# Last stage: odd batches summed by identity matmuls, longer runs in DRAM, word loads spread

## What was changed

There are four parts. In the last stage TensorE sums the odd batch of each pair: three FP32 matmuls with the identity add the two z blocks and `acc` in a PSUM bank, `W0` or `W1` by turns, and the statistics and ScalarE's normalisation of that batch read the bank. The bank is free again when ScalarE is through with its pair (`res_done`). VectorE takes the statistics of the odd batch first, and normalises the even batch of the last pair itself. Four neighbouring tokens now lie in one partition (token 4p + t where it was 128t + p), so that x, x1, z and the output move in runs of 2 KB where they moved in runs of 512 bytes; to fit this, ScalarE's copy of the attention output permutes columns. The shared units are placed 22 early, 5 between (one after every 12 routed units) and 5 at the end. The words that hold the experts' numbers hold 8 where they held 6, so that there are 9 and not 12, and TensorE's queue reads two of them in each of the last five early units where it read all in one place. The unit loops and the loops of the last stage are unrolled on all engines; before, only TensorE's units were.

```diff
-        EARLY = 18
-        LATE = 3
+        EARLY = 22
+        MIDS = 5
         SLOTS = 16
-        MID_SLOT = EARLY // 2 % (SLOTS // 2)
-        LATE_SLOT = (EARLY // 2 + 1) % (SLOTS // 2)
...
+        TURN = 8
+        GROUP = 12
+        UNITS = NSH + NRT
...
+        def shared_place(m):
+
+            return m // 2 % (SLOTS // 2), m % 2
+
+        def place(u):
+
+            v = u - EARLY
+            if v < 0:
+                return u, None
+            g = min(v // (GROUP + 1), MIDS)
+            p = v - g * (GROUP + 1)
+            if g < MIDS and p == GROUP:
+                return EARLY + g, None
+            n = GROUP * g + p
+            return (None, n) if n < NRT else (EARLY + MIDS + n - NRT, None)
...
-        def over_pairs(eng, body):
-
-            body(0, 0, 0)
-            body(1, 1, 0)
-            with eng.Fori(1, NPAIR // 2) as i:
-                body(2 * i, 0, i)
-                body(2 * i + 1, 1, i)
+        def over_pairs(body):
+
+            for p in range(NPAIR):
+                body(p, p % 2, p // 2)
...
-                sp.dma_start(x1_dram[bass.ds(c, 1)].rearrange("a (t p) d -> p (a t) d", p=P), x1[:, par])\
+                sp.dma_start(x1_dram[bass.ds(c, 1)].rearrange("a (p t) d -> p (a t) d", p=P), x1[:, par])\
...
-            over_rounds(sp, routed, shared)
-            sp.wait_ge(acc_done, EARLY)
-            load_shared(NB - 1, LATE_SLOT)
+            for n in range(NRT):
+                routed(n)
             for q in range(NRING):
-                sp.wait_ge(z_out[q], 2 * 16 * (ROUNDS if q < LAST_RING else ROUNDS - 1))
+                sp.wait_ge(z_out[q], 2 * 16 * len(range(q, NRT, NRING)))
 
             def load_z(b, r):
                 for k in range(2):
-                    sp.dma_start(z[:, r, k], z_dram[bass.ds(b * T + k * NTOK, T)].rearrange("(t p) d -> p t d", p=P))\
+                    sp.dma_start(z[:, r, k], z_dram[bass.ds(b * T + k * NTOK, T)].rearrange("(p t) d -> p t d", p=P))\
                         .then_inc(z_in[r], 16)
...
+            def refill(b):
+                if b % 2:
+                    sp.wait_ge(odd_full, b // 2 + 1)
+                else:
+                    sp.wait_ge(tot_done, b // 2 + 1)
+                load_z(b + ZRING, b % ZRING)
+
+            def store(b):
+                r = b % ZRING
+                if b == NB - 2:
+                    sp.wait_ge(last_done, 1)
+                else:
+                    sp.wait_ge(res_done, min(b + 1, NB - 1))
+                sp.dma_start(out[bass.ds(b, 1)].rearrange("a (p t) d -> p (a t) d", p=P), res[:, r // 2, NT * (r % 2):NT * (r % 2 + 1)])\
                     .then_inc(res_out[r], 16)
...
-            pool.iota(place_i[:, :, :], pattern=[[NTOK, 2], [P, NT]], base=0, channel_multiplier=1).then_inc(consts, 1)
+            pool.iota(place_i[:, :, :], pattern=[[NTOK, 2], [1, NT]], base=0, channel_multiplier=NT).then_inc(consts, 1)
...
-            def sum_choices(b, slot, i):
+            for n in range(NRT):
+                routed(n)
+
+            def sum_choices(p, slot, i):
                 pool.wait_ge(z_in[slot], 32 * (i + 1))
                 pool.tensor_tensor(z[:, slot, 0], z[:, slot, 0], z[:, slot, 1], ALU.add).then_inc(zsum_done, 1)
...
             def pair(p, r, i):
-                for h in range(2):
-                    sum_choices(2 * p + h, 2 * r + h, i)
-                if not (isinstance(p, int) and p == 0):
+                sum_choices(p, 2 * r, i)
+                if p > 0:
                     inv_std_pair(p - 1, 1 - r)
             pool.memset(eps8[:, :], EPS).then_inc(eps_set, 1)
-            over_pairs(pool, pair)
+            over_pairs(pair)
             inv_std_pair(NPAIR - 1, 1)
...
+            turns = []
+
+            def load_words(many):
+                for t in range(len(turns), min(len(turns) + many, PLACES // TURN)):
+                    turns.append(pe.value_load(turn_experts[0:1, t:t + 1], min_val=0, max_val=NE ** TURN - 1))
...
-            for m in range(10, EARLY - 2):
+            for m in range(10, EARLY - 5):
                 early(m)
             pe.wait_ge(table_done, 1)
-            turns = [pe.value_load(turn_experts[0:1, t:t + 1], min_val=0, max_val=NE ** TURN - 1)
-                     for t in range(PLACES // TURN)]
-            for m in (EARLY - 2, EARLY - 1):
-                early(m)
-            transposes(0, 0, 0)
-            for i in range(ROUNDS):
-                for p in range(ROUND if i < ROUNDS - 1 else LAST):
-                    (shared if is_shared(p) else routed)(i, p)
-            pe.wait_ge(sh_in[LATE_SLOT], 32 * (1 + len(range(LATE_SLOT, EARLY // 2, SLOTS // 2))))
-            for j in range(LATE):
-                slot, half = late_place(j)
-                gate_up(late_at(j), LAST + j, columns_of(slot, half), SHARED)
-                if j < 2:
-                    down_at(ROUNDS - 1, LAST - 2 + j)
-                else:
-                    down_late(j - 2)
-            for j in range(LATE - 2, LATE):
-                down_late(j)
+            for m in range(EARLY - 5, EARLY):
+                gate_up_early(m)
+                load_words(2)
+                down_early(m - 2)
+            transposes(0)
+            for u in range(EARLY, UNITS):
+                unit(u)
+            down_unit(UNITS - 2)
+            down_unit(UNITS - 1)
+
+            def sum_odd(p, r, i):
+                b, slot = 2 * p + 1, 2 * r + 1
+                pe.wait_ge(z_in[slot], 32 * (i + 1))
+                if p >= 2:
+                    pe.wait_ge(res_done, 2 * (p - 1))
+                parts = [z[:, slot, 0], z[:, slot, 1], acc[:, NT * b:NT * (b + 1), :]]
+                for n, part in enumerate(parts):
+                    mm = pe.matmul(W[r][:, :], ident[:, :], part.rearrange("p t d -> p (t d)"), start=(n == 0),
+                                   stop=(n == len(parts) - 1))
+                mm.then_inc(odd_full, 1)
+            pe.wait_ge(acc_done, NSH)
+            over_pairs(sum_odd)
...
-                act.copy(oT_raw[:, g, :], O[g % 2][:, :]).then_inc(o_read, 1)
+                act.copy(oT_raw[:, g, :].rearrange("p (t q) -> p t q", t=NT),
+                         O[g % 2][:, :].rearrange("p (q t) -> p t q", t=NT)).then_inc(o_read, 1)
...
             def pair(p, r, i):
                 act.wait_ge(shift_done, p + 1)
-                for h in range(2):
+                for h in range(1 if p == NPAIR - 1 else 0, 2):
                     b = 2 * p + h
-                    if not (isinstance(p, int) and p < 2):
+                    if p >= 2:
                         act.wait_ge(res_out[2 * r + h], 16 * i)
                     for t in range(NT):
-                        src = acc[:, bass.ds(NT * b + t, 1), :].rearrange("p o d -> p (o d)")
+                        src = W[r][:, t * P:(t + 1) * P] if h else acc[:, NT * b + t, :]
                         c = NT * h + t
                         ins = act.activation(res[:, r, c, :], src, ACT.Identity, scale=rstd2[:, r, c:c + 1],
                                              bias=shift2[:, r, c:c + 1])
                     ins.then_inc(res_done, 1)
-            over_pairs(act, pair)
+            over_pairs(pair)
...
-            def add_routed(b, slot):
-                dve.wait_ge(zsum_done, b + 1)
-                batch = acc[:, bass.ds(NT * b, NT), :]
+            copy_xT(0)
+            for u in range(EARLY, UNITS):
+                unit(u)
+            add_unit(UNITS - 3)
+            low_half(UNITS - 1, (UNITS - 1) % 2)
+            add_unit(UNITS - 2)
+            add_unit(UNITS - 1)
+
+            def add_routed(p, slot):
+                b = 2 * p
+                dve.wait_ge(zsum_done, p + 1)
+                batch = acc[:, NT * b:NT * (b + 1), :]
                 dve.tensor_tensor(batch, batch, z[:, slot, 0], ALU.add).then_inc(tot_done, 1)
 
-            def statistics(b, h):
-                dve.wait_ge(tot_done, b + 1)
+            def statistics(p, r, h):
+                if h:
+                    dve.wait_ge(odd_full, p + 1)
+                else:
+                    dve.wait_ge(tot_done, p + 1)
                 dve.sem_inc(parted, 1)
                 for t in range(NT):
-                    src = acc[:, bass.ds(NT * b + t, 1), :].rearrange("p o d -> p (o d)")
+                    src = W[r][:, t * P:(t + 1) * P] if h else acc[:, NT * 2 * p + t, :]
                     ins = dve.bn_stats(stats2[:, NT * h + t, :], src)
                 ins.then_inc(stats2_done, 1)
 
-            def aggregate(b, r, h):
-                dve.wait_ge(stats2_done, b + 1)
+            def aggregate(p, r, h):
+                dve.wait_ge(stats2_done, 2 * p + (1 if h else 2))
                 dve.sem_inc(parted, 1)
                 for t in range(NT * h, NT * (h + 1)):
                     ins = dve.bn_aggr(meanvar2[:, r, t, :], stats2[:, t, :])
...
                                          op0=ALU.mult, op1=ALU.mult).then_inc(shift_done, 1)
 
             def pair(p, r, i):
```

(208 more changed lines are left out.)

27 lines of the change are left out of this document (2 added, 25 removed).

## The computation

```python
x = _layernorm(x + attention(x))                      # o @ Wo.T + bo, softmax over 512 causal positions
logits = jnp.einsum('bsh,eh->bse', x, Wr) + rb
scores, idx = jax.lax.top_k(jax.nn.sigmoid(logits), 2)
cw = (jax.nn.one_hot(idx, 8) * scores[..., None]).sum(-2)
out = _expert(x, Wg_s, Wu_s, Wd_s)                    # silu(x @ Wg.T) * (x @ Wu.T) @ Wd.T, inner width 256
for e in range(8):
    out = out + cw[..., e:e + 1] * _expert(x, Wg[e], Wu[e], Wd[e])
x = _layernorm(x + out)
```

## The kernel as it stood

| what | value |
|---|---|
| median of 3 runs | 996.42 us (986.69 to 996.73) |
| the profiled execution: its own time, its span | 990.81 us, 988.9 us |
| busy, share of the span | PE 76%, DVE 66%, ACT 59%, POOL 60% |
| mean granted clock of TensorE | 0.893 of full speed |
| 930 to 940 us: PE, DVE busy; granted clock | 1.39, 1.98 us; 0.72 |
| 960 to 970 us: PE, DVE, ACT, POOL busy; granted clock | 0.00, 9.45, 6.65, 8.80 us; 0.50 |
| DMA share and rate from 960 to 970 us | 1.08, 313 GB/s |
| 640 to 900 us: idle time of ACT before silu that the profile puts to "remote" | 45.7 us in 13 stretches |

### One profiled run, no edit

The page is one execution under the profiler, slowest core; times in us unless marked ns, Lnnn a source line. Parts: engine busy times, 40 slices in busy tenths (PEclk is TensorE's granted clock), DMA queues, the critical chain, the costliest instruction groups (busy, mean ns, idle before and its releaser), DMA issues.

```text
span 988.9 us, 24131 instructions
## 1 busy us (share of the span) xinstructions
PE 755.6 (76%) x7568; PEld 478.0 (48%) x7568; DVE 657.0 (66%) x1712; ACT 585.3 (59%) x907; POOL 590.7 (60%) x899
## 2 busy tenths in 40 slices
PE   2799988988899899898998776577767777787500
PEld 2344544444444444444444365466655665675400
DVE  7648888778977879788885467454443444454386
ACT  1588976778677788677777533244444444453336
POOL 3456566788778888688687643045444444444385
PEclk8699998999998999799999988799999889899855
DMA  6001111111111111011011722311313131312197
GB/s 218 12 23 33 33 33 45 52 42 59 43 51 35 48 59 64 21 48 59 27 39 44 216 75 58 95 50 49 99 42 104 46 101 50 95 52 86 46 267 208
DMA packets 88791, 69.84 MB, mean 71 GB/s; under 512 B 8292, under 2 KB 77158, under 8 KB 88720
## 3 DMA queue, kind: packets, MB, share of 16 engines
q1 hardware_dynamic: 69456, 43.43, 15.4%
q0 software_dynamic: 8512, 17.06, 5.2%
q10 hardware_dynamic: 10752, 8.39, 2.9%
HBM read 38.16 MB, written 31.21 MB: 70 GB/s over the span
## 4 chain that ended last, share of the span: by engine, by line
PE 44%; DVE 15%; issue 15%; ACT 9%; POOL 7%; another core or an unknown queue 7%; DMA 2%; ACTq 1%; DVEq 0%; POOLq 0%; SPq 0%
PE O L758 12%; PE S L936 9%; PE S L743 7%; PE O L958 4%; ACT probs L1111 3%; PE W L717 3%; POOL probs L572 3%; ACT hid L1243 3%; PE W L783 3%; DVE hid L1682 2%; DVE prodA L1320 2%; POOL prodB L560 2%; DVE hid L1659 2%; POOL rows_scratch L265 1%
## 5 line engine op out<-in xcount | busy, mean ns | idle before, releaser
L1111 ACT ACTIVATE probs<-S 128x1024 f32<-128x1024 f32 x320 | 322.8, 1042 | 109.1 <-PE S L743 83.1
L572 POOL TENSOR_SCALAR_AFFINE_SELECT probs<-probs 128x256 f32<-128x256 f32 (+1 forms) x448 | 217.6, 513 | 128.1 <-ACT probs L1111 127.6
L651 POOL DMA_INDIRECT z_scratch<-y,rows x136 | 133.7, 983 | 186.3 <-ACT y L1216 155.8
L758 PE MATMUL O<-probs,v_aug 128*32 128x512 f32 (+3 forms) x2048 | 177.3, 467 | 11.5 <-POOL probs L572 11.5
L1682 DVE TENSOR_TENSOR hid<-hid 128x512 f16<-128x512 f32 x100 | 69.2, 692 | 171.0 <-ACT hid L1243 152.0
L1224 ACT ACTIVATE silu<-S 128x512 f32<-128x512 f32 x100 | 59.9, 599 | 193.5 <-PE S L936 122.6
L743 PE MATMUL S<-qkT 32*128 32x512 f16 (+3 forms) x1024 | 139.4, 314 | 30.2 <-PE S L743 12.2
L265 POOL DMA_INDIRECT rows_scratch<-xrow,slot_i x128 | 133.5, 1043 | 47.3 <-issue 28.9
L958 PE MATMUL O<-w_T,hid 128*128 (+1 forms) x1200 | 100.7, 234 | 76.0 <-DVE hid L1682 71.6
L958 PEld LDWEIGHTS O<-w_T,hid 128*128 128x128 f16 x1200 | 83.1, 105 | 96.2 <-issue 59.5
L936 PE MATMUL S<-xT_rt,w_T 128*128 128x256 f16 (+1 forms) x864 | 117.9, 289 | 6.8 <-issue 3.5
(11 more groups left out here) (158 smaller groups left out, 1132.9 us busy)
## 6 DMA issues: line engine op xcount, KB each, us to landing
rows<-rows_scratch SPq DMA_DIRECT2D x64, 130.0 KB, 2.5
z<-z_scratch SPq DMA_DIRECT2D x32, 256.0 KB, 4.3
xT<-in_x_cols ACTq DMA_DIRECT2D x16, 256.0 KB, 2.9
x_in<-in_L_attn_x ACTq DMA_DIRECT2D x16, 256.0 KB
x_scratch<-x SPq DMA_DIRECT2D x16, 256.0 KB, 2.5
x1T_scratch<-x1T SPq DMA_DIRECT2D x16, 256.0 KB, 2.1
xT_sh<-x1T_scratch SPq DMA_DIRECT2D x16, 256.0 KB, 6.0
x_in<-x_scratch SPq DMA_DIRECT2D x16, 256.0 KB, 6.4
```

The lines of the kernel that those rows point to most:

```text
L572: pool.affine_select(out=v, in_=v, compare_op=ALU.is_ge, fill=0.0, base=0, pattern=[[0, v.shape[1]], [1, P]], channel_multiplier=-1).then_ ...
L651: pool.indirect_dma_start(out=z_dram, in_=y[:, q, a, :], in_offset=None, out_offset=bass.IndirectOffsetOnAxis(ap=rows[:, q, a, P + 1:P + 2 ...
L758: mm = pe.matmul(O[g % 2][32 * j:32 * j + 32, kb * P:T], v_aug[:, par, kb, 4 * g + j, :], probs[:, g % 2, c, col:col + T - kb * P], start= ...
L1111: act.activation(probs[:, g % 2, c, :], S[(g + c) % 2][:, :], ACT.Exp, scale=-SCALE / SPLIT_UP ** 2).then_inc(s_exp, 1)
```

## A guess before measuring

The last stage was taken as bound by VectorE, then by a new loop costing about 26 us; 18 us given back left about 8 us longer, less 4 us from longer runs. Forecast 1000 us, range 982 to 1012.

## On the chip

New time over old: 1.0112, so slower.

The changed kernel took 1008.61 us (median), the kernel before 995.41 us in the same comparison: ratio 1.0112, interval 1.0057 to 1.0168. The forecast was 1000 us, with 982 to 1012 as range. The medians are of all executions, the ratios of the faster ones of each kernel alone. The profiled execution of the changed kernel took 1020.4 us (span 1018.7), some 12 us more than its median. About 10 us of that lie ahead of the expert units: the hidden values of the first unit were made at 573.5 us, and at 563.9 us before. The third of the experiments has the same attention stage and had 563.0, the first and the second have it too and had 571.6 and 570.2, so one trace of a kernel doesn't tell whose these 10 us are. They go with a lower granted clock of TensorE (0.91 against 0.97 from 200 to 300 us). So the two traces are compared by stretches.

The account below looks back on a forecast made before the run.

Parts of the forecast that it names:

- The step that there is a new loop, and which instructions are in it: Last stage: a PSUM bank's refill waits for ScalarE's whole pair, putting activations, matmuls, statistics, aggregates and a shift in series.
- The length of the loop: Last stage, shift to shift: 8 to 9.5 us, say 8.8; six such steps cost about 26 us more than before.
- The terms of ScalarE: Last stage's loop: ScalarE's eight activations take 8 x 0.38 us of each turn.
- The term of the three matmuls: Last stage's loop: TensorE's sum takes 3 x 0.64 to 3 x 1.2 us, more if the clock stays at 0.5.
- What is given back: Savings set against the loop's cost: 18 us from scatter tail and first load, word loads, last pair and first pair.
- longer runs: Middle and attention stage: otherwise unchanged, with some gain from longer runs, 4 us.
- the last pair: End of the last stage: sharing this pair between ScalarE and VectorE saves 2 us.
- the first pair: Start of the last stage: it needs less of VectorE and the longer runs load sooner, saving 3 us.
- The word loads: Word loads, in a gap of 5.74 us before, are spread, saving 4 us.
- The tail of the scatter and the first load: Before the last stage: five shared units hide the scatter's tail and first z load, about 9 us with the scatter.
- The middle: Middle of the kernel: taken with the attention stage as unchanged, but for 4 us gained from longer runs.
- the rival of the forecast: ScalarE's silu, 45.7 us idle on something remote: unrolled queues take away half, giving about 979 us; no separate chance given.

Follow-up runs that it names:

- The third of the experiments: Changed kernel with the last stage's sums as they were before, rest of the change kept: 972.89 us, ratio 0.9784 to the kernel before.
- the first and the second: Two variants of the changed kernel: four PSUM banks in place of two, 978.44 us; odd batch normalised first and bank asked back earlier, 1005.57 us.

## Afterwards

### Why the prediction was right, and where it was off

**The main cause.** The change made the last stage slower because it closed a loop over two PSUM banks: TensorE may sum the next odd batch only when ScalarE is through with the whole pair that used the bank, and the shift that ScalarE needs for its next pair comes only behind the statistics of that sum. A pair took 10.2 us, in which TensorE (4.85 us), ScalarE (3.0 us) and VectorE (2.1 us) worked one after the other, where it had taken 4.5 us with VectorE nearly always busy. With four banks and nothing else changed the kernel took 978.4 us in place of 1008.6, ratio 0.9782 to the kernel before, and the time from first to last shift fell from 64.3 to 30.2 us. With the new last stage alone in the kernel before, the time was 1027.7 us (ratio 1.0361).

**The step that there is a new loop, and which instructions are in it: right.** It was read from the waits in the diff, and the trace shows it piece by piece: six sums waited 33.4 us together for ScalarE's results. When ScalarE took the odd batch first and the bank was asked back after these four activations, the pair took 8.7 us in the trace. The timed runs of that kernel do not bear this out: 1005.6 us, ratio 1.0128 (1.0070 to 1.0187), where 9 us less would have given about 1.002. So the loop is shown by the four banks and by the new last stage alone, and this run adds its trace only.

**The length of the loop: 8.8 us forecast, 10.2 us measured.** The terms of ScalarE (8 x 0.38 = 3.0), of the statistics, aggregates and shift (2.1) held. The term of the three matmuls was mis-sized: 1.9 to 3.6 us forecast, 4.85 measured. The forecast took the 0.643 us of a row of FP32 instructions with 512 columns for the time of one matmul, but each FP32 matmul of the program stands in the trace as two instructions, so that three matmuls are six records. Their starts lie 0.43 us apart at a granted clock of 1.00 and 0.85 us apart at 0.50, and a sum took 2.74 us where it stood at 1.00 throughout and 5.47 us where it stood at 0.50 throughout (in the kernel that asks the bank back after four activations): these are the two bounds that the forecast had at 1.9 and 3.6. In the loop TensorE stood idle for over 5 us before each sum, the four records that read z (1.09 us each on average) ran at 0.50, the clock rose during the two that read `acc` (0.72 us), and the sum took 4.85 us. So the second record of each matmul, which was not counted, is the error, and the clock set how dear it was: at 1.00 the sum would have stayed within the forecast's bounds. The Trainium skill, "FP8 and Floating Point Precision", section "TensorE Precision Notes", says that true FP32 goes through the array in four passes; the trace shows two records for a matmul, and what goes on within a record no run here shows. So six steps cost 6 x (10.2 - 4.5) = 34 us, not 26; the trace's 64.3 - 31.8 us from first to last shift is the same number within 2 us.

**What is given back.** The forecast had 18 us, and 4 more for longer runs. With the old last stage and the rest of the change the kernel took 972.9 us in place of 993.6, so it is 21 us. Of the 22 forecast, 2 (the last pair) and a part of 3 (the first pair) belong to the new last stage, so the total is near the forecast, but it lies in other places. (The traces of these two kernels differ by 15.5 us: 10 less from unit 12 to unit 20, 8 less in the last stage, 3 less ahead of unit 12, 6 more in the middle.)

- The word loads were put at 4 us and gave about 9. Between units 12 and 20 the trace shows 33.1 us before and 22.0 after, and the one step from unit 15 to unit 16 fell from 10.9 to 2.2 us. TensorE's queue read twelve words there. With nine reads in one place again the stretch grew by 7.1 us.
- The tail of the scatter and the first load were put at 9 us. The first z block that the sums wait for landed 12.7 us after the last unit's hidden values before (942.2 against 929.5 us) and 6.7 us after them in the change (939.6 against 933.0), so 6 us were hidden. What the first pair and sooner loads gave, put at 3 us, no run separates.
- Sharing the last pair gave 2 us, as forecast: from the last shift to the end 6.9 us before and 4.8 after.
- The middle, taken with the attention stage as unchanged but for a gain of 4 us, lost some 6 us: from unit 20 to the last unit 283.6 us before, 289.7, 289.7, 286.3, 289.6 and 298.1 in the five kernels with the new unit order and unrolled unit loops, 284.5 in the one that kept the old. Which part of the change does it isn't settled. ScalarE's waits on what the profile calls remote did not shrink with the unrolling (from 642 to 929 us: 58.1 us before, 80.8 us after, 59.5 us with the old last stage and the rest of the change), so the rival of the forecast, that they would, is not borne out.

**How much of it was luck.** By the traces the loop cost 8 us more than forecast, the middle came out 10 us worse and the first load 3 us worse; only the word loads, 5 us better, stand against them. That is 16 us over the forecast, and the two traces do lie 20 us apart, with the 10 us ahead of the units set aside, where 4 us were forecast. The medians lie 13 us apart, and the time, 8.6 us above the forecast, fell 3.4 us short of the upper end of the range. So the mechanism was right, and that the number stayed in the range was in part luck. Of the three outcomes, within 1% had a chance of 0.53 and slower by over 1% one of 0.28; the measured 1.1% (0.6 to 1.7) lies on the border of the two.

**Why TensorE's help brings nothing even without the loop.** With four banks VectorE is down to 6.5 to 7.5 of 10 us and GpSimd to 7.1, but the kernel is no faster than the one that leaves TensorE out (ratios 0.9782 and 0.9784 to the kernel before), and the shifts are as far apart (30.2 and 30.1 us). What both have in common is the DMA engines, with a share of 0.93 to 1.00 and 308 to 327 GB/s. A pair moves six blocks of 256 KB, four of z and two of output, whoever adds them: an estimate from 326 GB/s is 4.8 us a pair, and the chain of waits with four banks shows 9.66 us for two pairs. That the DMA engines set the pace is argued from this, not shown: without TensorE's help VectorE (9.57 of 10 us) and GpSimd (9.80) were full as well, and with four banks each load also waited for a sum to free its slot of z.

Before the change the share was 1.08 and the rate 313 GB/s from 960 to 970 us, with runs of 512 bytes (a packet's whole time is counted where it starts, so a share can pass 1). For a full share that is 290 GB/s, against 327 with runs of 2 KB, 13% more. The Trainium skill, "DMA: Bandwidth & Descriptors", section "Specifications", puts the least transfer for line rate at 512 bytes; here the rate for the same busy time still rose from 512 bytes to 2 KB, and the measurement decides. How much of the time the longer runs are worth no run separates.

### What to carry to other kernels

When work moves to an idle engine, write down what its buffer waits for, and go round once: if the consumer that frees the buffer needs something that is made behind the next use of it, the engines' times add up in place of overlapping, and more buffers undo it (here two more banks were worth 30 us). Then look for the next loop: with four banks it was the slots of z, refilled only when a sum was done. Before any of this, ask what the stage would be bound by if the relieved engine were free: here VectorE at 9.45 of 10 us stood beside DMA engines at a share of 1.08, and relief of the compute engines alone brought nothing. And count the records that one instruction of the program leaves in the trace before taking a row's mean as its price. Reads of values into a queue's registers cost that queue's own time; spread by twos over five units they no longer showed (22.7 us from unit 12 to unit 20, against 29.8 with all in one place).

### What was not expected of the hardware

- Each FP32 matmul with 512 columns stood as two instructions, 0.43 us apart at a granted clock of 1.00 and 0.85 us apart at 0.50, so that adding three blocks of 128 x 512 by identity took 4.85 us in the loop, where GpSimd's sum of two such blocks had taken 1.27 us and VectorE's addition to `acc` 0.81 us.
- The loop also cost clock. With two banks TensorE worked 4.9 of 10 us at a mean granted clock of 0.66, and each sum of the loop began at 0.50, after over 5 us in which TensorE was idle. With four banks it worked 7.1 of 10 us at 0.83; the sums took 4.3 to 4.6 us where the clock fell to 0.50 within them and 2.86 us where it stayed at 1.00.
- Twelve reads of a word into TensorE's queue made a gap of about 9 us between two units, nine in one place one of about 6.
